# 128 lanes in every indirect transfer, and 110 columns in the bucket products of a graph network kernel

### Which function is being tuned?

```python
# x: (6250, 256), src, dst: (100000,) with dst sorted, edge_attr_64: (100000, 64), all float32
def _L0_gnn_ref(x, edge_index, edge_attr, u, batch, W1, b1, W2, b2):
    src = edge_index[0]
    sums = segment_sum(edge_attr, src, num_segments=n)             # edge rows summed by src
    counts = segment_sum(ones, src, num_segments=n)
    edge_attr_agg = sums / maximum(counts, 1.0)[:, None]
    combined = concatenate([x, edge_attr_agg, u[batch]], axis=1)
    return relu(combined @ W1 + b1) @ W2 + b2

def _L1_gnn_ref(x, W, edge_index):
    h = x @ W
    deg = segment_sum(ones_like(dst), dst, num_segments=N)
    deg_inv_sqrt = where(deg > 0, rsqrt(maximum(deg, 1)), 0.0)
    msgs = h[src] * (deg_inv_sqrt[src] * deg_inv_sqrt[dst])[:, None]
    return segment_sum(msgs, dst, num_segments=N)

x = x + _L0_gnn_ref(layernorm(x), edge_index, edge_attr_64, ...)
x = x + _L0_ffn_ref(layernorm(x)[None], ...)[0]   # top-2 of 8 experts from the mean token, then a layer norm
x = x + _L1_gnn_ref(layernorm(x), L1_gnn_W, edge_index)
x = x + _L1_ffn_ref(layernorm(x)[None], ...)[0]   # top-1 of 8 experts, each token routed by its own logits
```

### Which lines change?

Every indirect transfer gets 128 lanes where it had 125. The buffers and index tiles it reads are widened to 128 partitions, the three spare lanes of the row buffers are filled once, and in the scatters they write to spare rows behind each sorted region, at places that one iota sets. The gathers fill three more partitions that nothing reads. In a sorted row the two index columns now stand first, so that the attributes, the one and 45 columns of zeros kept beside them on chip form 110 adjacent columns; the bucket product moves all 110 where it moved 65, and adds zeros to the 45 columns behind its bucket. The sorted rows in HBM stay 67 values long.

```diff
...
+LOW, DST, AT, ONE = 0, 1, 2, DE + 2
+SW = 112
...
-        sorted_rows = [dram(f"sorted{c}", CG[c] * GA * BR, RW) for c in range(len(CB))]
+        sorted_rows = [dram(f"sorted{c}", CG[c] * GA * BR + (128 - P) * EB * CB[c], RW) for c in range(len(CB))]
...
+        xh_all = sb("xh", [128, 2, GT, D])
+        xh = xh_all[0:P, :, :, :]
...
-        wk_area = sb("wk", [P, 2 * GT * D])
...
+        yb_all = sb("yb", [128, 2, GT, D])
+        yb = yb_all[0:P, :, :, :]
+        wk_area = sb("wk", [128, 2 * GT * D])
...
+        src_all, src_f, dst_f = ends[:, 0:ET], ends[0:P, 0:ET], ends[0:P, ET:2 * ET]
...
+        idx_all = [sb("idx_a", [128, 2, EB], u32), sb("idx_b", [128, 2, EB], u32)]
+        idx_a, idx_b = (i[0:P, :, :] for i in idx_all)
...
+        pos_all = big[:, 12000:12000 + ET]
+        pos = pos_all[0:P, :]
+        spare_rows = x_area[:, 0:ET].bitcast(i32)
...
-        va = [area_.rearrange("p (t d) -> p t d", t=EB) for area_ in (
...
-        to_row = [idx_a[:, 0, :], idx_a[:, 1, :], idx_b[:, 0, :], idx_b[:, 1, :]]
-        rows2, o = cut(big, BR, 0, NS * GA * RW)
-        node_hot, _ = cut(big, BR, o, 2 * GA * BR)
+        va_all = [area_.rearrange("p (t d) -> p t d", t=EB) for area_ in (
+            yb_all[:, :, :, :].rearrange("p s t d -> p (s t d)")[:, 0:EB * RW], wk_area[:, 0:EB * RW],
+            xh_all[:, :, :, :].rearrange("p s t d -> p (s t d)")[:, 0:EB * RW], mid[:, 9386:9386 + EB * RW])]
+        va = [v_[0:P, :, :] for v_ in va_all]
+        to_row = [idx_all[k // 2][:, k % 2, :] for k in range(NV)]
+        rows2, o = cut(big, BR, 0, NS * GA * SW)
+        node_hot, o = cut(big, BR, o, 2 * GA * BR)
...
-        mg4 = mid[0:P, 0:4 * HW * D].rearrange("p (s t d) -> p s t d", s=4, t=HW)
+        mg4_all = mid[:, 0:4 * HW * D].rearrange("p (s t d) -> p s t d", s=4, t=HW)
+        mg4 = mg4_all[0:P, :, :, :]
...
+        idx4 = idx_all[0][:, :, :].rearrange("p s (j k) -> p (s j) k", j=2)
...
-        lo_hot, o = cut(big, P, 0, EB * P)
+        lo_hot, o = cut(big, P, 0, EB * 128)
...
         lo_hot = lo_hot.bitcast(bf16).rearrange("p (s t q) -> p s t q", s=2, t=EB)
...
+        from_idx = idx_all[0][:, :, 0:ST]
+        out_idx = idx_all[1][:, :, 0:ST]
...
+        xe_all = big[:, 0:2 * ST * XW].rearrange("p (s t d) -> p s t d", s=2, t=ST)
+        xe = xe_all[0:P, :, :, :]
...
-        sorted_v = [t.rearrange("(p t) d -> p t d", p=BR) for t in sorted_rows]
...
+        sorted_v = [t[0:CG[c] * GA * BR, :].rearrange("(p t) d -> p t d", p=BR) for c, t in enumerate(sorted_rows)]
...
+        s_spare, BACK = s_back, 16 * NV
...
-                sp.dma_start(va[k][:, :, 0:DE], attr[c][:, i:i + EB, :]).then_inc(s_va[k], 16)
+                sp.dma_start(va[k][:, :, AT:ONE], attr[c][:, i:i + EB, :]).then_inc(s_va[k], 16)
...
+            for spare_lanes in (yb_all[P:128, :, :, :].rearrange("p s t d -> p (s t d)"), wk_area[P:128, :], xh_all[P:128, :, :, :].rearrange("p s t d -> p (s t d)"),
...
+                act.dma_start(spare_lanes, a["edge_attr_64"][0:48, :].rearrange("(p r) d -> p (r d)", p=128 - P)).then_inc(s_spare, 16)
...
-                act.activation(va[k][:, :, CW:CW + 1], src_lo[:, n].unsqueeze(2), ACT.Copy)
+                act.activation(va[k][:, :, LOW:LOW + 1], src_lo[:, n].unsqueeze(2), ACT.Copy)
...
-                    act.activation(va[k][:, :, CW + 1:RW], dst_p[:, n].unsqueeze(2), ACT.Copy)
-                act.activation(to_row[k], pos[:, n], ACT.Copy).then_inc(s_col, 1)
...
+                    act.activation(va[k][:, :, DST:DST + 1], dst_p[:, n].unsqueeze(2), ACT.Copy)
+                act.activation(to_row[k], pos_all[:, n], ACT.Copy).then_inc(s_col, 1)
...
+            act.wait_ge(s_const, 2)
...
-                act.dma_start(rows2[:, s], sorted_v[c][:, j * GA:(j + 1) * GA, :]).then_inc(s_srow[s], 16)
+                act.dma_start(rows2[:, s, :, 0:RW], sorted_v[c][:, j * GA:(j + 1) * GA, :]).then_inc(s_srow[s], 16)
...
+                act.activation(idx4[:, slot, :], src_all[:, bass.ds((HB0 + hb) * HW, HW)], ACT.Copy).then_inc(s_idx, 1)
...
-                nc.gpsimd.memset(va[k][:, :, DE:CW], 1.0).then_inc(s_pool, steps.up())
+                nc.gpsimd.memset(va[k][:, :, ONE:RW], 1.0).then_inc(s_pool, steps.up())
...
+            nc.gpsimd.iota(spare_rows, [[128 - P, ET]], base=-P, channel_multiplier=1).then_inc(s_pool, steps.up())
...
+                i_ = nc.gpsimd.tensor_scalar(pos_all[:, n], spare_rows[:, n], float(CG[c] * GA * BR - (128 - P) * EB * CFIRST[c]), None, ALU.add)
...
-                    nc.gpsimd.indirect_dma_start(sorted_rows[c], bass.IndirectOffsetOnAxis(to_row[k][:, i:i + 1], 0), va[k][:, i, :], None).then_inc(s_put[k], 16)
+                    nc.gpsimd.indirect_dma_start(sorted_rows[c], bass.IndirectOffsetOnAxis(to_row[k][:, i:i + 1], 0), va_all[k][:, i, :], None).then_inc(s_put[k], 16)
...
+            pool.wait_ge(s_spare, 16 * NV)
...
-                    nc.gpsimd.indirect_dma_start(mg4[:, s, i, :], None, h_rows, bass.IndirectOffsetOnAxis(idx4[:, s, i:i + 1], 0)).then_inc(s_gk[s], 16)
+                    nc.gpsimd.indirect_dma_start(mg4_all[:, s, i, :], None, h_rows, bass.IndirectOffsetOnAxis(idx4[:, s, i:i + 1], 0)).then_inc(s_gk[s], 16)
...
-                    nc.gpsimd.indirect_dma_start(out, bass.IndirectOffsetOnAxis(out_idx[:, es, GT * j + t:GT * j + t + 1], 0), yb[:, j % 2, t, :],
+                    nc.gpsimd.indirect_dma_start(out, bass.IndirectOffsetOnAxis(out_idx[:, es, GT * j + t:GT * j + t + 1], 0), yb_all[:, j % 2, t, :],
...
-                    nc.gpsimd.indirect_dma_start(xe[:, es, t, :], None, x3_rows, bass.IndirectOffsetOnAxis(from_idx[:, es, t:t + 1], 0)).then_inc(s_xe[j % 2], 16)
+                    nc.gpsimd.indirect_dma_start(xe_all[:, es, t, :], None, x3_rows, bass.IndirectOffsetOnAxis(from_idx[:, es, t:t + 1], 0)).then_inc(s_xe[j % 2], 16)
...
+                    dve.wait_ge(s_const, 2)
...
+            v.memset(rows2[:, :, :, RW:SW], 0.0).then_inc(s_start, 1)
...
-                    v.tensor_copy(keep[:, :, bass.ds(g * GA, GA)], rows2[:, s, :, CW:RW].rearrange("p t c -> p c t")).then_inc(s_keep, 1)
+                    v.tensor_copy(keep[:, :, bass.ds(g * GA, GA)], rows2[:, s, :, 0:AT].rearrange("p t c -> p c t")).then_inc(s_keep, 1)
                 v.tensor_tensor(node_hot[:, s % 2], lo_near.unsqueeze(1).to_broadcast([BR, GA, BR]),
-                                rows2[:, s, :, CW:CW + 1].to_broadcast([BR, GA, BR]), ALU.is_equal).then_inc(s_hot2, 1)
+                                rows2[:, s, :, LOW:LOW + 1].to_broadcast([BR, GA, BR]), ALU.is_equal).then_inc(s_hot2, 1)
...
-                v.tensor_tensor(lo_hot[:, s], lo_keys.unsqueeze(1).to_broadcast([P, EB, P]),
...
+                v.tensor_tensor(lo_hot[:, s], lo_keys.unsqueeze(1).to_broadcast([P, EB, 128]),
...
-                mm(ps[:, k, 0:PB * CW], z[0:1, 0:BR], z[0:1, 0:PB * CW], start=True, stop=True)
+                mm(ps[:, k, :], z[0:1, 0:BR], z[0:1, 0:512], start=True, stop=True)
+            pe.wait_ge(s_start, 3)
...
-                    i_ = mm(banks[:, bass.ds(o_, CW)], node_hot[:, s % 2, i, :], rows2[:, s, i, 0:CW], start=False, stop=True, skip_group_check=True)
+                    i_ = mm(banks[:, bass.ds(o_, SW - AT)], node_hot[:, s % 2, i, :], rows2[:, s, i, AT:SW], start=False, stop=True, skip_group_check=True)
...
-                    i_ = mm(ps[0:P, 4, 0:2 * E * ST], lo_hot[:, c % 2, i, :], token_parts[:, c % 2, i, :, :].rearrange("p k q -> p (k q)"),
+                    i_ = mm(ps[:, 4, 0:2 * E * ST], lo_hot[:, c % 2, i, :], token_parts[:, c % 2, i, :, :].rearrange("p k q -> p (k q)"),
...
```

More of the change, by code:

```diff
@@ L149, in build @@
         h_parts = dram("h_parts", TB * BR, 2 * D)
-        ends_kept = dram("ends_kept", P, 3 * ET)
+        ends_kept = dram("ends_kept", 128, 3 * ET)
         tab_kept = dram("tab_kept", BR, 2 * ND * TB + ND)
@@ L162, in build @@
         inv = sb("inv", [BR, TB])
-        xh = sb("xh", [P, 2, GT, D])
+        xh_all = sb("xh", [128, 2, GT, D])
+        xh = xh_all[0:P, :, :, :]
         xTg = area("xTg", [128, 2, 2, N])
-        yb = sb("yb", [P, 2, GT, D])
-        wk_area = sb("wk", [P, 2 * GT * D])
-        wk = wk_area[:, :].rearrange("p (s t d) -> p s t d", s=2, t=GT)
+        yb_all = sb("yb", [128, 2, GT, D])
+        yb = yb_all[0:P, :, :, :]
+        wk_area = sb("wk", [128, 2 * GT * D])
+        wk = wk_area[0:P, :].rearrange("p (s t d) -> p s t d", s=2, t=GT)
         ends = area("ends", [128, 2 * 8 * N])
         KEPT = 3 * ET
-        src_f, dst_f = ends[0:P, 0:ET], ends[0:P, ET:2 * ET]
+        src_all, src_f, dst_f = ends[:, 0:ET], ends[0:P, 0:ET], ends[0:P, ET:2 * ET]
         not_dst = ends[0:P, 2 * ET:KEPT]
         aT = ends[0:DE, KEPT:KEPT + 2 * N].rearrange("p (s n) -> p s n", s=2)
-        idx_a = sb("idx_a", [P, 2, EB], u32)
-        idx_b = sb("idx_b", [P, 2, EB], u32)
+        idx_all = [sb("idx_a", [128, 2, EB], u32), sb("idx_b", [128, 2, EB], u32)]
```

(70 more changed lines are left out.)

### Where does the old version spend its time?

How to read it: one execution, slowest core, us unless ns; L and a number is a source line. 1 busy time by engine, 2 the same in 40 slices (tenths; PEclk the granted TensorE clock), 3 DMA queues, 4 the chain that set the end, 5 groups by cost and what they waited for, 6 DMA issues and landing times.

```text
span 3018.1 us, 49410 instructions
## 1 busy us (share of the span) xinstructions
PE 2210.8 (73%) x14401; PEld 2035.0 (67%) x14402; DVE 1902.3 (63%) x2789; ACT 956.9 (32%) x2698; POOL 2073.8 (69%) x1728
## 2 busy tenths in 40 slices
PE   0000036778998986899699995888987874798997
PEld 0000035657888886877599994777776663798997
DVE  8879976742333322246566676974654548699887
ACT  0000002220111111023366663555554431554553
POOL 5777887777777777301066664877778773788786
PEclk9999997885555555579899997998998987899999
DMA  6543344455444445212111213677777767232221
GB/s 208 151 120 90 91 114 144 144 156 139 119 118 109 119 93 152 69 48 77 61 31 52 61 51 108 191 197 188 196 192 190 194 176 167 96 92 63 71 81 33
DMA packets 342450, 358.37 MB, mean 119 GB/s; under 512 B 210345, under 2 KB 249625, under 8 KB 342062
## 3 DMA queue, kind: packets, MB, share of 16 engines
q1 hardware_dynamic: 210475, 196.63, 22.5%
q0 software_dynamic: 105984, 93.52, 13.6%
q10 hardware_dynamic: 25853, 66.46, 7.1%
HBM read 241.19 MB, written 122.74 MB: 121 GB/s over the span
## 4 chain that ended last, share of the span: by engine, by line
PE 43%; POOL 25%; DVE 13%; issue 12%; DMA 4%; ACT 1%; DVEq 0%; SPq 0%; POOLq 0%; ACTq 0%
POOL sorted L1111 19%; PE ps L2172 14%; POOL mid L1187 5%; PE ps L2221 3%; PE ps L2321 3%; PE ps L2340 2%; PE ps L2199 2%; PE ps L2276 2%; PE ps L2278 2%; PE ps L2277 2%; PE ps L2298 2%; PE ps L2299 2%; PE ps L2297 2%; DMA h_in_r<-h_parts 1%; DVE hT L1760 1%
## 5 line engine op out<-in xcount | busy, mean ns | idle before, releaser
L2172 PE MATMUL ps<-big 128*128 128x65 f32 x2380 | 528.5, 419 | 85.9 <-issue 56.5
L2172 PEld LDWEIGHTS ps<-big 128*128 128x128 f32 x2380 | 514.0, 331 | 101.6 <-issue 100.8
L1187 POOL DMA_INDIRECT mid<-h_rows,idx_a x400 | 484.2, 1211 | 131.1 <-issue 113.0
L1525 DVE TENSOR_TENSOR big<-ps,big 128x1792 f32<-128x1792 f32 x85 | 171.5, 2020 | 204.7 <-PE ps L2172 165.5
L1111 POOL DMA_INDIRECT sorted<-yb,idx_a x200 | 239.2, 1196 | 84.0 <-issue 60.3
L1120 POOL TENSOR_TENSOR rstd<-var,neg_half 125x2 f32<-125x2 f32 (+1 forms) x75 | 64.2, 856 | 325.2 <-DVE var L1580 325.0
L1111 POOL DMA_INDIRECT sorted<-wk,idx_a x200 | 237.6, 1188 | 60.9 <-issue 60.0
L1111 POOL DMA_INDIRECT sorted<-mid,idx_b x200 | 237.5, 1187 | 60.9 <-issue 60.3
L1111 POOL DMA_INDIRECT sorted<-xh,idx_b x200 | 237.3, 1187 | 60.9 <-issue 60.6
L1758 DVE TENSOR_TENSOR mid<-ps,xTg 128x256 bf16<-128x256 f32 (+1 forms) x245 | 122.1, 498 | 213.2 <-PE ps L2331 211.4
L1760 DVE TENSOR_TENSOR hT<-ps,mid 128x608 bf16<-128x608 f32 (+3 forms) x245 | 254.6, 1039 | 0.0
(11 more groups left out here) (369 smaller groups left out, 6220.0 us busy)
## 6 DMA issues: line engine op xcount, KB each, us to landing
h_in_r<-h_parts SPq DMA_DIRECT2D x245, 256.0 KB
big<-sorted ACTq DMA_DIRECT2D x85, 469.0 KB, 3.9
sorted<-hT SPq DMA_DIRECT2D x73, 469.0 KB, 7.2
mid<-in_L_ffn_w SPq DMA_DIRECT2D x16, 1024.0 KB
hid_x<-hT ACTq DMA_DIRECT2D x25, 500.0 KB
mid<-hid_x SPq DMA_DIRECT2D x25, 500.0 KB
h_parts<-h_part_r SPq DMA_DIRECT2D x25, 480.0 KB
mid<-h_rows,idx_a POOLq DMA_INDIRECT x400, 4.6
```

Source lines behind the costliest of these rows:

```text
L1187: nc.gpsimd.indirect_dma_start(mg4[:, s, i, :], None, h_rows, bass.IndirectOffsetOnAxis(idx4[:, s, i:i + 1], 0)).then_inc(s_gk[s], 16)
L1525: v.tensor_tensor(node_hot[:, s % 2], lo_near.unsqueeze(1).to_broadcast([BR, GA, BR]), rows2[:, s, :, CW:CW + 1].to_broadcast([BR, GA, BR] ...
L2172: i_ = mm(banks[:, bass.ds(o_, CW)], node_hot[:, s % 2, i, :], rows2[:, s, i, 0:CW], start=False, stop=True, skip_group_check=True)
```

### How fast was the old version?

| what | value |
|---|---|
| time, median of 3 runs | 3019.16 us (3011.81 to 3021.8) |
| profiled execution, own time | 3019.95 us |
| its span, granted TensorE clock (mean) | 3018.1 us, 0.841 |
| busy: TensorE, weight load, GpSimd, VectorE, ScalarE | 2210.8, 2035.0, 2073.8, 1902.3, 956.9 us |
| chain that ended last: largest lines | GpSimd scatter L1111 19%, bucket products L2172 14%, GpSimd gather L1187 5% |
| bucket products L2172, first and last start | 689.0 and 1297.8 us |
| scatters L1111, first and last start | 27.9 and 1230.1 us |
| slices of 75.5 us with the granted clock at about half | those from 679 to 1283 us |

### What happened to the run time?

Change in run time: -7.2%.

The changed kernel takes 2802.26 us (median of 8 runs, 2798.75 to 2807.55) against 3019.43 us before: a ratio of 0.9283 (0.927 to 0.9296), or 217 us less. The profiled execution took 2802.1 us, its span is 2800.2 us, and its mean granted clock is 0.919.

The account below looks back on a forecast made before the run. It took GpSimd's scatters and TensorE's bucket products to bind the stretch up to 1,300 us; 17 us gained gave 3002 us, faster products plus some 75 us from gathers about 2720 us, and it chose 2850 us between, range 2680 to 3012.

Parts of the forecast that it names:

- which engine sets the pace: Up to 1,300 us: GpSimd paces the scatters, 1.49 us each, 1,194 us for 800, and the stage before the bucket products.
- what the zero columns bring: Bucket products: 110 columns fit under the weight load, clock rises to 2.4 GHz, a group falls from 6.9 to 4.4 us.
- why the lane count matters: Indirect transfers: the largest count up to 16 dividing the rows sets the engines, 5 for 125 rows, 16 for 128.
- The sum: Whole kernel: products end at 689 + 85 x 4.4, near 1,070 us, gathers free some 75 us, together about 2720 us.
- the point: Whole kernel: predicted time of 2850 us, with scatters expected clearly cheaper, between 3002 and 2720 us.
- the lanes' gain: Scatters and gathers with 128 lanes: expected clearly cheaper than 1.49 us, with no row showing such a transfer.
- two bounds: Whole kernel: 3002 us at an unchanged 1.49 us per scatter, about 2720 us if GpSimd stops being the limit.
- the bound: Gather stage: the 400 gathers free at most TensorE's idle 26 us in 200, some 75 us.
- Ten groups: Bucket products behind the last scatter: the only groups to gain while scatters cost 1.49 us, about 17 us.
- The 0.7 us: Bucket products: time added to 28 x 0.132 us of instructions to give 4.4 us a group.
- the way to slower: Bucket products: clock stays at 0.50, instructions lengthen to about 300 ns, groups end some 180 us later, near 3190 us; slower 0.08.

### Why was the prediction right, and where a step of it failed?

**The main cause.** The change made the kernel 217 us faster because an indirect transfer of 128 lanes holds GpSimd for 958 ns where one of 125 lanes held it for 1187 ns (gathers 946 against 1211), and GpSimd sets the pace of both the sort and the gather stage. With the lanes alone and the products back at 65 columns the kernel took 2803.26 us, the same as the full change at 2802.26; with the products alone and 125 lanes it took 3016.45 us against 3018.3 for the kernel before, measured beside it. The forecast was 2850 us in a range of 2680 to 3012.

**Right: which engine sets the pace.** The forecast said that GpSimd paces both the sort of the edge rows, also before the bucket products begin, and the gather stage. The first bucket product now starts 87.0 us earlier, the last 111.9 us earlier, and the 400 gathers take 522 us (1759.8 to 2282.0) instead of 604 (1875.6 to 2480.1). Between the first and the last bucket product only 24.9 of these 111.9 us are gained, as there GpSimd is no longer the limit after the change (see "what the zero columns bring").

**Right: why the lane count matters.** The forecast set 5 engines for 125 rows against 16 for 128, and no price on either. With kinds of transfer set to 112, 120, 96, 124, 126 and 127 lanes, GpSimd needed 942, 993, 919, 1307, 997 and 2580 ns each. So 128 is no case of its own: what costs is a count with a small largest divisor up to 16, 5 for 125, 4 for 124 and 1 for 127. The Trainium skill (DMA: Bandwidth & Descriptors, "Why a DMA increments its semaphore by 16 and not by 1") states that the number of engines is chosen by this divisor. The trace agrees as far as it goes: a scatter's rows went out in 16 shares of 8 with 128 lanes, in 5 shares of 25 with 125 and in 4 shares of 31 with 124, and the more rows a share had, the longer GpSimd was held; which engine moved a share is not recorded.

**Missing: the earlier start, and luck in the total.** The sum let the bucket products start at 689 us in every case, though the forecast itself says that GpSimd paces the stage before them, and shortened their stretch of 609 us to some 375 at best. The runs show nearly the reverse: the start moved by 87 us, to 602, and the stretch shrank by 25 us, to 584. The two misses have opposite signs, so it is in part luck that 2802 us lies near the point of 2850, in a range 332 us wide.

**Mis-sized: the lanes' gain.** The point stood on a place between two bounds, 3002 us if a scatter stayed at 1.49 us and 2720 us if GpSimd ceased to be the limit. One transfer fell from 1.49 to 1.26 us, and the kernel landed 48 us below the point. (The gathers were read as 1.49 us apart too; by their first and last start it is 1.51 us, and 1.31 after.) The gather stage gave 82.3 us where the bound allowed 75: that bound counted TensorE's idle time alone, but in 1875 to 2487 us before and 1759 to 2288 us after its busy time fell too, from 516.12 to 474.54 us, with the clock up from 0.92 to 0.97. The last stage, left out of the sum, gave 19.8 us; its token gathers fell from 1239 to 989 ns each, and no run separates their part in it.

**Wrong: what the zero columns bring.** The forecast had a group of bucket products fall from 6.9 to 4.4 us at the full clock, 17 us at once and up to some 210 us when GpSimd allows. (Ten groups at 2.5 us less would be 25 us and not 17; the measured gain at 125 lanes was 2 us, within the noise.) The first half is so: the clock rose from 0.50 to 0.79 (750 to 900 us), and the products' busy time fell from 528.5 to 396.7 us. But the groups still start some 6.8 us apart. The 0.7 us that the sum put on top of the products was taken for a fixed gap; it is the end of a second chain that runs beside them. In the median group TensorE's sequencer, which works out where in PSUM each product goes, spends 1.7 us on the load of seven words, 1.95 us on their range checks and 3.1 us until the next load, most of it on the addresses of the 14 products: 6.8 us, and beside them 6.2 us of products looked like the limit. With the checks left out the same 110-column kernel took 2716.72 us, and one with 65 columns 2742.85 us: 86 and 60 us less than with the checks. So after the change this sequencer, and not GpSimd, sets the pace between the first and the last bucket product. The 110 columns are worth 26 us without the checks and nothing with them.

**Not met: the way to slower.** It supposed that the clock stays at 0.50 and that 110 columns lengthen each instruction from 222 to 300 ns. The clock rose to 0.79. The slowest group of 28 instructions behind the last scatter took 6.25 us at a granted clock of 0.51, or 223 ns each, as much as one of 65 columns (6.23 us). (The sum is off as well: 180 us on 3019 is 3199 and not 3190.) That 110 columns fit under the pace of such an instruction was read rightly: at the full clock 28 of them take 3.37 us, 120 ns each. That this pace is the weight load's stays an argument.

### What carries over to other kernels?

Give an indirect transfer a lane count that 16 divides, with spare lanes that write to spare rows; here 125 lanes cost 24% more of GpSimd's time than 128, and 127 cost 2.6 times as much (2580 ns against 989 for the token gathers). Before making a stage's matmuls faster, look at what TensorE's sequencer does between them: where the place of each product is loaded into registers, checked and computed, the products can be busy for 87% of their stretch (528.5 of 609 us here) and a second chain beside them can still set the pace. A gap is a fixed cost only if it stays the same when the work beside it shrinks.

### What did the runs show of the hardware?

- GpSimd's time for one indirect transfer: 919, 942 and 958 ns for 96, 112 and 128 lanes, so 16 more lanes cost only 16 to 23 ns while 16 divides them; 127 lanes cost 2580 ns. The size of a row hardly shows: 958 ns for scattered rows of 268 bytes, 946 ns for gathered rows of 1 KB.
- The rows of one indirect transfer went out in as many equal shares as the largest divisor up to 16 of their number: 16 shares with 128, 112 and 96 lanes, 15 with 120, 5 with 125 and 4 with 124, by the sizes of the DMA packets.
- Zeros beside the data raised the granted clock at no cost in instruction time: in the bucket products it went from 0.50 with 65 columns to 0.79 with 110, and to 0.92 (750 to 900 us) where the checks were left out as well. With 110 columns and 125 lanes it swung from group to group: one of 3.37 us at 1.00 (2.4 GHz), a pause of 3.49 us, then one of 5.87 us at 0.54, most of it at 1.2 GHz. With 65 columns it stayed at 0.50 even where TensorE was busy 150.00 of 150 us, without the checks.
- A load of seven words into TensorE's registers took 1.06 us at least and 1.7 us in the median. The Trainium skill (DMA: Bandwidth & Descriptors, "Latency and other measured facts") gives a floor of about 600 ns for such a load; none here came near it, the least being 1.06 us.
- Seven range checks in each of 85 groups cost 60 us of a 2.8 ms kernel with products of 65 columns and 86 us with 110, though each assertion itself lasts 18 ns: one check takes 0.28 us from start to start, of which the register operation ahead of the assertion is 146 ns.
